# Four token tiles normalised by VectorE instead of ScalarE, with new instruction orders

### What is the reference?

```python
h = jnp.take(weight.T, tokens, axis=0) + bias                  # 2048 x 256 a core
x = (h - m) / jnp.sqrt(v + 1e-5)                               # first normalisation
B_t = x @ WB.T + bB; Delta = softplus(x @ Wd.T + bd)           # 64 states, one step
dA = exp(A * Delta); dB = (dA - 1) / (A + EPS) * B_t
conv = cumprod(dA, axis=1); Ct = shifted conv                  # along the tokens
s = cumsum(dB / (Ct + EPS), axis=1)
h = h + (Ct * (Ct * s)) @ Wo.T + bo
y = layer_norm(layernorm(h)) @ ternary(w1).T + b1              # 256 -> 1024
y = layer_norm(gelu(y)) @ ternary(w2).T + b2                   # 1024 -> 256
out = h + y
```

### What does the change do?

VectorE normalises tiles 8 to 11 as it does all others. The shift `nb1` and ScalarE's four normalising activations are gone. The instruction lists of VectorE, ScalarE, GpSimd and TensorE are laid anew. Two more of the 32 `u_hi` go from ScalarE to VectorE (23 and 9). The lists behind the first products are left out below; they hold the same calls in another order.

```diff
-HI_ACT = ((0, 0), (0, 1), (0, 3), (0, 6), (0, 4), (0, 7), (1, 2), (1, 0), (1, 1), (1, 4), (1, 5), (1, 7), (2, 1),
-          (2, 2), (2, 5), (2, 4), (2, 6), (2, 7), (3, 0), (3, 1), (3, 2), (3, 3), (3, 5), (3, 6), (3, 7))
-HI_DVE = ((0, 2), (0, 5), (1, 3), (1, 6), (2, 3), (2, 0), (3, 4))
+HI_ACT = ((0, 0), (0, 2), (0, 4), (0, 3), (0, 5), (0, 6), (1, 0), (1, 3), (1, 1), (1, 7), (1, 5), (2, 0), (2, 5),
+          (2, 1), (2, 3), (2, 4), (3, 0), (3, 1), (3, 3), (3, 4), (3, 5), (3, 7), (3, 6))
+HI_DVE = ((0, 1), (0, 7), (1, 4), (1, 2), (1, 6), (2, 2), (2, 7), (2, 6), (3, 2))
...
-ACT_NORMALISES = (8, 9, 10, 11)
...
-        nb1 = sb("nb1", [P, TILES])
...
-            gather(0); gather(1); gather(3); gather(2); gather(7); gather(4); gather(5); gather(6); gather(8)
-            gather(9); gather(10); gather(11); gather(13); gather(14); gather(12); gather(15)
-            inverse_deviation2(0, 4); inverse_deviation2(4, 4); add_squares(0, 0); add_squares(0, 1); add_end(0)
-            inverse_deviation2(8, 4); add_squares(1, 0); add_squares(1, 1); inverse_deviation2(12, 4); square_mean(0)
-            hidden_scales(0); add_end(1); add_squares(2, 0); add_squares(2, 1); square_mean(1); hidden_scales(1)
-            add_end(2); square_mean(2); add_end(3); hidden_scales(2); square_mean(3); hidden_scales(3)
+            gather(0); gather(1); gather(2); gather(3); gather(5); gather(4); gather(6); gather(10); gather(8)
+            gather(7); gather(9); gather(11); gather(14); gather(13); gather(12); gather(15); inverse_deviation2(0, 4)
...
-            def normalise1(first, tiles):
-                act.wait_ge(nb1_done, ACT_NORMALISES.index(first) + tiles)
-                for t in range(first, first + tiles):
-                    nc.scalar.activation(xn[:, t, :], E[:, t, :], ACT.Identity, scale=rs1[:, t:t + 1],
-                                         bias=nb1[:, t:t + 1]).then_inc(xn_done[t // QT], 1)
 
...
-            lay_bias(1); softplus_of_a(); lay_bias(2); lay_bias(3); rough_deviation1(0, 2); rough_deviation1(2, 2)
-            weight_sums(0); copy_xt(0); round_weights(0); rough_deviation1(4, 2); input_term(0); decay_input(0)
-            decay_input(1); softplus_part(0); rough_deviation1(6, 2); weight_sums(1); input_term(1)
-            rough_deviation1(8, 4); step_decay(0); decay(0); round_weights(1); copy_xt(1); square_decay(0)
-            normalise1(8, 4); decay_input(2); input_term(2); rough_deviation1(12, 2); rough_deviation1(14, 2)
-            input_term(3); decay_input(3); copy_xt(2); softplus_part(1); whole_w2(); copy_xt(3); step_decay(1)
-            decay_input(4); input_term(4); decay_input(5); softplus_part(2); input_term(5); decay(1); high_x(0)
-            square_decay(1); decay(2); square_decay(2); step_decay(2); gelu(0, 0); gelu(0, 1); high_hidden(0, 0)
...
+            softplus_of_a(); lay_bias(1); lay_bias(2); rough_deviation1(0, 2); rough_deviation1(2, 2); lay_bias(3)
+            weight_sums(0); copy_xt(0); round_weights(0); input_term(0); rough_deviation1(4, 2); weight_sums(1)
+            decay_input(0); rough_deviation1(6, 2); decay_input(1); softplus_part(0); rough_deviation1(8, 4)
+            round_weights(1); input_term(1); decay(0); copy_xt(1); step_decay(0); whole_w2(); rough_deviation1(12, 2)
+            square_decay(0); input_term(2); decay_input(2); decay_input(3); input_term(3); softplus_part(1)
+            rough_deviation1(14, 2); copy_xt(2); decay_input(4); copy_xt(3); step_decay(1); input_term(4)
+            decay_input(5); softplus_part(2); decay(1); input_term(5); square_decay(1); high_x(0); decay(2)
+            step_decay(2); square_decay(2); gelu(0, 0); gelu(0, 1); square(0, 0); gelu(0, 2); gelu(0, 3)
...
-            def shift1(first, tiles):
-
-                end = first + tiles
-                dve.wait_ge(rs1_done, end)
-                nc.vector.scalar_tensor_tensor(nb1[:, first:end], mv1[:, first:end, 0], -1.0, rs1[:, first:end], ALU.mult,
-                                               ALU.mult).then_inc(nb1_done, tiles)
 
...
-            attention_bias(); add_token_bias(0); column_parts(); attention_constants(); stats1(0, 2)
-            add_token_bias(2); aggregate1(0, 2); stats1(2, 2); inverse_deviation1(0, 2); normalise1(0, 2)
-            aggregate1(2, 2); inverse_deviation1(2, 2); normalise1(2, 2); gains(); weight_scale(0); add_token_bias(4)
-            stats1(4, 2); aggregate1(4, 2); stats1(6, 2); clip(0); aggregate1(6, 2); stats1(8, 4)
-            inverse_deviation1(4, 2); step_sizes(0); aggregate1(8, 4); sum_steps(0); inverse_deviation1(6, 2)
-            carry_steps(0); inverse_deviation1(8, 4); weight_scale(1); normalise1(4, 2); normalise1(6, 2); correct(0)
-            shift1(8, 4); step_input(0); stats1(12, 2); reciprocal(0); aggregate1(12, 2); terms(0); stats1(14, 2)
-            sum_terms(0); ternary_w1(); carry_terms(0); aggregate1(14, 2); state_out(0); clip(1)
-            inverse_deviation1(12, 2); inverse_deviation1(14, 2); normalise1(14, 2); residual(0); normalise1(12, 2)
-            residual(1); stats2(0); stats2(1); hidden_bias(); step_sizes(1); aggregate2(0); sum_steps(1); mask_w2()
-            carry_steps(1); normalise2(0); step_sizes(2); step_input(1); sum_steps(2); correct(1); carry_steps(2)
-            reciprocal(1); terms(1); low_x(0); sum_terms(1); correct(2); carry_terms(1); state_out(1); reciprocal(2)
...
+            gains(); column_parts(); attention_bias(); attention_constants(); add_token_bias(0); stats1(0, 2)
+            aggregate1(0, 2); add_token_bias(2); inverse_deviation1(0, 2); stats1(2, 2); normalise1(0, 2)
+            aggregate1(2, 2); inverse_deviation1(2, 2); normalise1(2, 2); weight_scale(0); add_token_bias(4)
+            stats1(4, 2); stats1(6, 2); aggregate1(4, 2); aggregate1(6, 2); clip(0); inverse_deviation1(4, 2)
+            stats1(8, 4); inverse_deviation1(6, 2); aggregate1(8, 4); weight_scale(1); normalise1(4, 2); step_sizes(0)
+            inverse_deviation1(8, 4); sum_steps(0); normalise1(6, 2); carry_steps(0); clip(1); normalise1(8, 4)
+            correct(0); stats1(12, 2); reciprocal(0); step_input(0); aggregate1(12, 2); terms(0); sum_terms(0)
+            inverse_deviation1(12, 2); carry_terms(0); stats1(14, 2); state_out(0); aggregate1(14, 2); ternary_w1()
+            residual(0); inverse_deviation1(14, 2); step_sizes(1); normalise1(14, 2); normalise1(12, 2); residual(1)
+            stats2(0); sum_steps(1); stats2(1); step_input(1); aggregate2(0); carry_steps(1); mask_w2(); normalise2(0)
+            step_sizes(2); correct(1); sum_steps(2); reciprocal(1); carry_steps(2); hidden_bias(); terms(1); low_x(0)
+            sum_terms(1); correct(2); carry_terms(1); state_out(1); reciprocal(2); step_input(2); terms(2)
...
             warm_up(); widen_bias(); turn1(0); weight_sums(0); project(0); project(1); weight_sums(1); turn1(1)
-            project(2); project(3); turn1(2); attention_out(0); attention_out(1); hidden_shift(); turn1(3); project(4)
...
+            project(2); project(3); turn1(2); attention_out(0); attention_out(1); project(4); turn1(3); hidden_shift()
```

More of the change, by code:

```diff
@@ L269, in lm_tower @@
         first_biased, bo_steps, bo_ready = sem("first_biased"), sem("bo_steps"), sem("bo_ready")
-        st1_done, mv1_done, ln1_done, y1_done, y1_a_done, y1_b_done, rs1_done, nb1_done = (
-            sem(k) for k in ("st1_done", "mv1_done", "ln1_done", "y1_done", "y1_a_done", "y1_b_done", "rs1_done", "nb1_done"))
+        st1_done, mv1_done, ln1_done, y1_done, y1_a_done, y1_b_done, rs1_done = (
+            sem(k) for k in ("st1_done", "mv1_done", "ln1_done", "y1_done", "y1_a_done", "y1_b_done", "rs1_done"))
         xn_done = [sem(f"xn_done{q}") for q in range(QUADS)]
@@ new lines, in _ @@
+            decay_input(5); softplus_part(2); decay(1); input_term(5); square_decay(1); high_x(0); decay(2)
+            step_decay(2); square_decay(2); gelu(0, 0); gelu(0, 1); square(0, 0); gelu(0, 2); gelu(0, 3)
+            high_hidden(0, 0); square(0, 2); gelu(0, 4); copy_sums(); high_hidden(0, 2); gelu(0, 5); gelu(0, 6)
+            square(0, 4); gelu(0, 7); high_hidden(0, 4); high_x(1); square(0, 6); high_hidden(0, 3); high_hidden(0, 5)
+            gelu(1, 0); gelu(1, 1); gelu(1, 2); high_hidden(0, 6); gelu(1, 3); high_hidden(1, 0); gelu(1, 4)
@@ new lines, in _ @@
+            high_hidden(1, 3); gelu(1, 5); high_x(2); gelu(1, 6); square(1, 0); square(1, 2); square(1, 4); gelu(1, 7)
+            high_hidden(1, 1); square(1, 6); gelu(2, 0); high_hidden(1, 7); gelu(2, 1); gelu(2, 2); gelu(2, 3)
+            gelu(2, 4); high_hidden(1, 5); high_hidden(2, 0); gelu(2, 5); high_x(3); high_hidden(2, 5)
+            high_hidden(2, 1); gelu(2, 6); square(2, 0); square(2, 2); gelu(2, 7); square(2, 4); high_hidden(2, 3)
+            high_hidden(2, 4); square(2, 6); gelu(3, 0); gelu(3, 1); high_hidden(3, 0); gelu(3, 2); gelu(3, 3)
@@ L590, in _ @@
```

(54 more changed lines are left out.)

20 lines of the change are left out of this document (4 added, 16 removed).

### What does the profiler show before the change?

How to read it: one execution, slowest core, us unless ns; L and a number is a source line. 1 busy time by engine, 2 the same in 40 slices (tenths; PEclk the granted TensorE clock), 3 DMA queues, 4 the chain that set the end, 5 groups by cost and what they waited for, 6 DMA issues and landing times.

```text
span 140.0 us, 2047 instructions; the slowest of 8 cores (136.2 to 140.0 us)
## 1 busy us (share of the span) xinstructions
PE 105.3 (75%) x600; PEld 70.3 (50%) x600; DVE 116.7 (83%) x333; ACT 102.8 (73%) x159; POOL 53.4 (38%) x58
## 2 busy tenths in 40 slices
PE   5930049014989760799999999999999999999900
PEld 5800048014756140233446466756687767868900
DVE  5819677959989968947689994989999899999973
ACT  3080368999999999964987977799899896778000
POOL 5778888840000400000060606118372207549150
PEclk9999999955599985556999999999999999999995
DMA  1878999760000000000015690075209864279435
GB/s 9 115 184 216 270 207 172 108 78 2 0 0 5 2 0 0 0 0 0 0 37 112 129 161 14 0 150 108 52 2 169 169 117 150 44 106 147 157 114 186
DMA packets 9075, 12.22 MB, mean 87 GB/s; under 512 B 932, under 2 KB 7464, under 8 KB 9064
## 3 DMA queue, kind: packets, MB, share of 16 engines
q0 software_dynamic: 4704, 7.34, 31.3%
q1 hardware_dynamic: 4360, 4.75, 12.5%
HBM read 4.75 MB, written 2.10 MB: 49 GB/s over the span
## 4 chain that ended last, share of the span: by engine, by line
PE 58%; ACT 19%; issue 7%; DMA 6%; DVE 6%; POOL 1%; DVEq 1%; POOLq 0%; ACTq 0%
PE H L1083 22%; PE O L1115 10%; PE X L1068 5%; PE X L1115 5%; DMA E<-table,idx 5%; PE T L998 3%; ACT bt L448 3%; PE O L1129 3%; PE X L1129 3%; PE X L1052 2%; ACT xb L438 2%; ACT xnT L431 2%; PE X L1064 2%; ACT acc L566 1%; ACT u_lo L555 1%
## 5 line engine op out<-in xcount | busy, mean ns | idle before, releaser
L503 ACT ACTIVATE gf<-H,b_eff,gelu_scale 128x512 f32<-128x512 f32 x32 | 24.6, 776 | 9.3 <-PE H L1083 8.9
L1083 PE MATMUL H<-x_hi,t 128*128 128x512 f16 x64 | 26.0, 406 | 4.4 <-issue 4.4
L1083 PE MATMUL H<-x_lo,t 128*128 128x512 f16 x64 | 25.9, 405 | 0.0
L774 DVE SCALAR_TENSOR_TENSOR u_lo<-gf,g_s,u_hi 128x512 f16<-128x512 f32 x32 | 23.0, 746 | 0.0
L998 PE MATMUL T<-ident,xn 128*128 128x128 f32 x64 | 10.3, 314 | 16.3 <-DVE xn L655 14.2
L367 POOL TENSOR_SCALAR rs<-mv 128x4 f32<-128x4 f32 x4 | 2.1, 532 | 42.3 <-DVE mv L621 42.3
L998 PEld LDWEIGHTS T<-ident,xn 128*128 128x128 f32 x64 | 8.5, 162 | 18.7 <-DVE xn L655 15.0
L512 ACT ACTIVATE u_hi<-gf,g_s 128x512 f16<-128x512 f32 x25 | 17.1, 716 | 0.0
L360 POOL DMA_INDIRECT E<-table,idx x10 | 15.6, 1562 | 3.4 <-issue 3.4
L527 ACT ACTIVATE sq<-gf 128x1024 f32<-128x1024 f32 x16 | 16.4, 1051 | 0.2
L1115 PE MATMUL O<-t,u_lo 128*128 128x258 f16 x64 | 14.8, 272 | 0.0
(11 more groups left out here) (162 smaller groups left out, 253.5 us busy)
## 6 DMA issues: line engine op xcount, KB each, us to landing
sq<-sq POOLq DMA_DIRECT2D x6, 512.0 KB, 4.8
E<-end_bias_b POOLq DMA_DIRECT2D x4, 512.0 KB, 5.6
out<-E SPq DMA_DIRECT2D x3, 512.0 KB, 3.7
sq<-w_t SPq DMA_DIRECT2D x2, 512.0 KB
acc<-w_t SPq DMA_DIRECT2D x4, 256.0 KB
mat<-mats SPq DMA_DIRECT2D x1, 384.0 KB, 6.9
E<-table,idx POOLq DMA_INDIRECT x16, 6.0
out<-E SPq DMA_DIRECT2D x1, 256.0 KB, 2.2
```

The costliest lines, as they stand in the source:

```text
L503: nc.scalar.activation(gf[:, m, :], H[m % 2][:, :], ACT.Gelu, scale=gelu_scale[:, :], bias=b1_eff[:, m:m + 1]).then_inc(gelu_done, 1)
L774: nc.vector.scalar_tensor_tensor(u_lo[:, g % 2, m, :], gf[:, m, :], g2_s[:, m:m + 1], u_hi[:, g % 2, m, :], ALU.mult, ALU.subtract).then_i ...
L1083: last = nc.tensor.matmul(H[m % 2][:, :], t1[:, k, m * P:(m + 1) * P], x[:, g % 2, k, :], start=(k == 0 and x is x_hi), stop=(k == KD - 1 ...
```

### How long did it take before?

| | |
|---|---|
| time, median of 3 runs | 141.58 us (141.49 to 144.15) |
| profiled execution | 141.69 us, span of its slowest core 140.0 us |
| spans of the 8 cores | 136.2 to 140.0 us |
| granted TensorE clock of the cores, mean | 0.853 to 0.941 |
| busy share: PE, VectorE, ScalarE, GpSimd | 75%, 83%, 73%, 38% |
| one `u_hi` on ScalarE / on VectorE | 716 ns (25 of them) / 520 ns (7 of them) |
| `square_decay` of a 256-wide unit on ScalarE | 0.42 us |
| shift for tiles 8 to 11 on VectorE | 159 ns |

### Did it help?

Change in run time: +3.0%.

The kernel became slower: 145.78 us, median of 4 runs (145.65 to 147.3). The ratio to the kernel before is 1.0297 (145.78 / 141.58), with a 95% interval of 1.0194 to 1.04: slower is clear, slower by over 2% is not quite.

A forecast was written before the change was run, and what follows sets the result against it. Up to about 57 us ScalarE's and VectorE's lists bound the kernel, then TensorE is busy without a gap. First product 1.0 us earlier less about 0.2: 141.6 - 0.8 = 140.8 us, range 138.3 to 143.0 us.

The forecast's parts named there:

- Step 1: Ahead of the first product the chain lies mostly on ScalarE; ScalarE loses 1.65 us net, VectorE gains 1.52 us net.
- Step 2: The first product, which began at 56.82 us before, was expected about 1 us earlier.
- Step 3: From the first product on TensorE is busy without a gap, so the end moves with that start.
- Step 4: Behind the first product, two more u_hi on VectorE cost 1.04 us; about 0.2 us of the gain is lost.
- Step 5: TensorE's granted clock, 0.78 in 57 to 76 us, can move the slowest core one or two us either way.
- The case named for the other side: VectorE bounds both stages: turn2(0) ends 1.5 us later, two u_hi cost 1.0 us more, time about 144.1 us.

### Why was the prediction wrong?

**The main cause.** VectorE, which took over the normalisation, was itself the bound ahead of the first product. The first product, from which TensorE is busy to the end, begins later, and latest on the core that ends last: 60.53 us there, where it was 56.82 us on the slowest core before. That is 3.71 of the 3.9 us between the two spans. Two things add up. The new lists are later on every core: from the transposition of the second quad to the first product the six cores of each trace whose clock did not fall need 25.1 us instead of 23.4. The delay is there first on VectorE, whose `state_out(0)`, the end of the first unit's recurrence, comes 2.74 us later from that point on all eight cores, whatever their clock. On core 0 VectorE worked for 16.62 of the 18.44 us from there to its second normalisation, where it had been 14.66 of 15.39 us: two thirds of the 3.05 us are work. On core 0 this made the first product 1.86 us later (57.68 against 55.82 us). On the slowest core the granted clock then fell to 0.50 in 43 to 49 us, under the projection `project(4)`, which took 3.78 us where core 0 took 1.99, and ScalarE and VectorE waited in a row behind it: 2.85 us more than on core 0. The slowest core before had lost 1.00 us to its own core 0, as its second quad was transposed 1.00 us later, and 1.86 + 2.85 - 1.00 = 3.71. With products that nobody reads put into TensorE's waits in both kernels, the first product was still 2.0 us later on the mean core, and by the medians the kernel after still stood 1.46 us behind: that part is the lists. The gap between the slowest cores of the two kernels shrank from 2.85 to 1.6 us: that is what points to the clock. How much of the slowdown is clock stays open, as the ratio of the two kernels was 1.0297 without these products and 1.027 with them.

**Step 1, the chain ahead of the first product lies mostly on ScalarE, so work taken from ScalarE's list brings that product forward, and VectorE takes only a part of this back: wrong, and this is the step that failed.** The prediction set 1.65 us less on ScalarE against 1.52 us more on VectorE and let ScalarE's side win by about 1 us; no row gave that 1 us. The chain before did run through ScalarE, and ScalarE was busy for 9.65 of 10 us, but VectorE and TensorE stood close behind it. When the normalisation alone was moved, with every other call in its old place, VectorE's `state_out(0)` came 1.22 us later, the whole of what VectorE had been given (1.38 us of normalising less 0.16 us of shift). ScalarE, with 2.07 us less to do, began `high_x(0)` 0.6 us later and not earlier: its freed time turned into waits, 1.40 us for a projection and 0.52 us for VectorE. TensorE waited 1.03 us for VectorE ahead of the last transposition. The first product came 0.6 us later on the three cores whose clock was undisturbed there, and the median of all cores rose from 138.9 to 140.45 us. A chain of waits shows who came last, not how far behind the next one stood.

**Step 2, the first product about 1 us earlier: wrong in sign.** It came 1.86 us later on core 0, whose clock did not fall in 43 to 49 us, and 3.71 us later on the slowest. One normalisation on VectorE was priced rightly (0.42 us forecast, 0.41 measured), and four in a row overlap and took 1.38 us instead of 1.68; the delay that it hands on was not. The second normalisation began 3.05 us later on core 0, counted from the transposition of the second quad, about twice the 1.5 us by which VectorE's work was reckoned to grow. What was not walked through was the new lists' order. It makes `state_out(0)` another 1.5 us later than the move does, and the first product another 1.1 us. It also builds the row of waits that a low clock stretches: `step_input(1)` now stands ahead of the second normalisation and waits for ScalarE's `step_decay(1)`, which stands behind `copy_xt(3)` and `decay_input(4)`, which waits for `project(4)`. The Trainium skill, in "TensorE: Matmul & The Clock Gate", section "Architectural detail: the array is 16× 32×32, not 1× 128×128", says that ScalarE's and VectorE's queues are strictly first in, first out. The trace agrees: on the slowest core VectorE waited 3.23 us at `step_input(1)`, with work behind it.

**Step 3, the end moves with the first product: right for the two slowest cores, in part by luck.** They needed 83.2 us before and 83.4 us after from that start to the end, both with a low clock in 56 to 68 us (0.61 and 0.50). The mean of the eight cores went from 81.6 to 80.2 us, with the clock.

**Step 4, two more high halves on VectorE give back about 0.2 us: not seen.** With TensorE's waits filled by products that nobody reads, and so the clock at full level from the first product on, the traced cores need 79.2 to 79.7 us from there to the end after and 79.6 to 80.2 us before, so this part of the new lists as a whole costs nothing. The two high halves were not moved by themselves.

**Step 5, the clock can move the slowest core by one or two us either way: the mechanism was right, the size too small, and it was treated as noise.** In one execution after the change, core 3 was 2.85 us behind core 0 at the first product and lost 3.8 us more from there to its end, 6.6 us in all. In the trace before, no core carried both: the slowest had a clock of 0.61 in 56 to 68 us but 1.00 in 43 to 49 us; the two with 0.72 in 43 to 49 us had 0.86 later and ended at 139.2 and 137.8 us. After the change the slowest core had nearly the same mean clock in all four runs (0.825 to 0.827), on another core each time. The metric takes the worst pattern that occurs on any of eight cores, so a change that keeps the median of the cores (138.9 and 138.6 us) can still raise the median of the slowest from 141.2 to 144.05 us. The same page of the Trainium skill, section "What's actually happening", says that the window over which the chip watches TensorE's activity runs freely and does not start anew with the kernel. The trace fits that and does not prove it: two cores whose VectorE and ScalarE had run within 0.3 us of each other up to 43.8 us got clocks of 0.50 and 1.00 in 43 to 49 us.

**The case named for the other side,** VectorE as the bound and 144.1 us, came nearest, and its first half came true: VectorE was the bound ahead of the first product. The transposition that feeds the first product began 3.28 us later on core 0 (52.44 instead of 49.16 us), where 1.5 us was named. It also took 1.97 instead of 1.09 us at a low clock, without delaying the first product, which followed its start by 5.23 to 5.25 us on all eight cores. The second half did not come true: the part behind the first product costs nothing more.

What stays open: which of the new neighbours ahead of `state_out(0)` cost the 1.5 us that the orders add there. With `turn1(3)`, `step_decay(1)` and `normalise2(0)` put back into their old places ahead of their neighbours the kernel took 146.41 us, but this could not show it, as all three stand behind that step; `project(4)` then waited for VectorE and the first product came later still, with all eight cores at a clock of 0.50 to 0.77 in 43 to 49 us. The new orders without the move were not tried.

### What carries over to other kernels?

Before work is taken off the engine on the critical chain, look for its next wait: here ScalarE was busy for 9.65 of 10 us and, with 2.07 us taken off, only waited, while the engine that got the work handed on all of it. To find where a delay begins, count the same few steps on every core from a common start: a step that is equally late on all eight cores is late by the lists, one that is late on some cores only has another cause, here the clock. In a kernel whose time is the slowest of eight cores, read the spread of the cores, not one core: ask which low-clock stretches can fall on the path, and whether the change lets two of them fall on one core. Where two orders are compared, work put into TensorE's waits, sized by a measured row so that it fits, helps to part the order's own cost from the clock's, if the kernel before gets it as well.

### What was not expected of the hardware?

The fall of the clock did not wait for an idle TensorE: on core 3 it was low through 43 to 49 us, with TensorE busy for 6.00 of 6.00 us there and 4.34 of 5.00 us in the 5 us before; core 0, busy for only 3.89 of those 5 us, kept 1.00. (In these 5 us the clock was 0.84 on core 3 and 0.98 on core 0.) Core 3 had been back at full level only from 39.0 to 42.5 us when it fell, and the longest gap in TensorE's work in that time was 0.66 us. Nor did the rise come with the work: low through 56 to 68 us, though TensorE was busy without a gap from 60.53 us on. With three calls put back, `turn1(3)` ahead of `project(4)` among them, TensorE waited 0.76 to 1.64 us for VectorE ahead of that transposition, and all eight cores had a low clock behind it (0.50 to 0.77 in 43 to 49 us), while the kernel after, which fills that wait, kept six of eight at 1.00. The wait alone does not decide it: with the move alone it was 0.78 to 1.03 us, and three of eight cores kept 1.00.
